# Fused attention and gated projection on eight cores: the stores of finished rows issued by GpSimd in place of SyncE

### What does this kernel compute?

```python
xn = layernorm(x)                                  # x: 4 x 2048 x 4096
q, k, v = xn @ Wq.T + bq, xn @ Wk.T + bk, xn @ Wv.T + bv   # 32 query heads, 16 key/value heads of 128
s = softmax(causal(q @ k.T) * SCALE) @ v
logits = xn @ router_W.T                           # 8 experts, best 2, softmax weights w_dense
base = xn @ base_W.T
inc = einsum(einsum(xn, lora_A) * w_dense, lora_B)
g = silu(base + inc * 2)
out = x + s * g
```

### Which lines change?

The function `store` moves from SyncE's program to GpSimd's. GpSimd issues each store at the same item of ORDER at which SyncE did, with the same wait (the addition of x has landed) and the same semaphore; the last two stores and the final wait for all stores move as well. SyncE is left with the constants at the start and the transposes.

```diff
@@ gpsimd_program
+            def store(s):
+                i, qb, _ = step_of(s)
+                f = base_no(i, qb)
+                E.wait_ge(sem["x_add%d" % (f % G)], 16 * (f // G + 1))
+                E.dma_start(out[i, 128 * qb:128 * qb + 128, :],
+                            gslot[f % G]).then_inc(sem["out_st%d" % (f % G)], 16)
+
             done = 0
             for it in ORDER:
                 if it[0] == "P":
...
+                elif it[0] == "O" and it[1] >= 4 and step_of(it[1])[2] == 0:
+                    store(it[1] - 2)
                 elif it[0] == "O" and step_of(it[1])[2] == 1:
...
                     E.wait_ge(sem["o_ev"], s + 1)
                     E.dma_start(gslot[f % G], xsel[i, 128 * qb:128 * qb + 128, :],
                                 accum_op=ALU.add).then_inc(sem["x_add%d" % (f % G)], 16)
+            store(NSTEP - 2)
+            store(NSTEP - 1)
+            for n in range(G):
+                E.wait_ge(sem["out_st%d" % n], 16 * len(range(n, NF, G)))
@@ sync_program
-            def store(s):
-                i, qb, _ = step_of(s)
-                f = base_no(i, qb)
-                E.wait_ge(sem["x_add%d" % (f % G)], 16 * (f // G + 1))
-                E.dma_start(out[i, 128 * qb:128 * qb + 128, :],
-                            gslot[f % G]).then_inc(sem["out_st%d" % (f % G)], 16)
-
             for it in ORDER:
                 if it[0] == "VT":
                     transpose_v(it[1], it[2])
-                elif it[0] == "O" and it[1] >= 4 and step_of(it[1])[2] == 0:
-                    store(it[1] - 2)
                 elif it[0] == "X":
...
-            store(NSTEP - 2)
-            store(NSTEP - 1)
-            for n in range(G):
-                E.wait_ge(sem["out_st%d" % n], 16 * len(range(n, NF, G)))
```

### What does the profiler show before the change?

How to read it: one execution, slowest core, us unless ns; L and a number is a source line. 1 busy time by engine, 2 the same in 40 slices (tenths; PEclk the granted TensorE clock), 3 DMA queues, 4 the chain that set the end, 5 groups by cost and what they waited for, 6 DMA issues and landing times.

```text
span 1732.8 us, 35498 instructions; the slowest of 8 cores (1721.5 to 1732.8 us)
## 1 busy us (share of the span) xinstructions
PE 1659.0 (96%) x11598; PEld 1022.8 (59%) x11784; DVE 734.2 (42%) x1671; ACT 553.7 (32%) x1072; POOL 259.6 (15%) x339
## 2 busy tenths in 40 slices
PE   4799999999999999999999999999999999999987
PEld 1333466665666566656666466665666566665666
DVE  0478744544343334333434334343434333333454
ACT  2355123333332232332232323232323223223433
POOL 2001101112111210130111211111111211112001
PEclk9999999999999999999999999999999999999999
DMA  9995526969665965696756956669655967669557
GB/s 152 173 173 68 60 44 97 117 98 133 100 87 89 132 95 86 100 123 91 111 87 88 138 90 93 95 101 121 99 85 90 135 86 106 89 87 143 87 91 120
DMA packets 443390, 180.24 MB, mean 104 GB/s; under 512 B 316368, under 2 KB 440400, under 8 KB 440656
## 3 DMA queue, kind: packets, MB, share of 16 engines
q0 software_dynamic: 115824, 85.55, 39.0%
q1 hardware_dynamic: 327392, 92.42, 32.2%
HBM read 154.35 MB, written 16.78 MB: 99 GB/s over the span
## 4 chain that ended last, share of the span: by engine, by line
PE 87%; DMA 7%; issue 3%; DVE 2%; ACT 1%; SPq 0%; another core or an unknown queue 0%; POOL 0%; DVEq 0%; ACTq 0%; POOLq 0%
PE pj L566 42%; PE pj L578 25%; PE Ob L746 6%; PE S L732 6%; DMA pp<-pp 4%; DMA ws<-w 2%; PE S L643 2%; PE S L566 1%; PE Ob L566 1%; DMA out<-gt 1%; PE pj L584 1%; DVE negm L897 1%; PE S L595 1%; ACT pp L1018 0%; SPq L1121 0%
## 5 line engine op out<-in xcount | busy, mean ns | idle before, releaser
L566 PE MATMUL pj<-xn,ws 128*128 128x512 bf16 x3755 | 868.5, 380 | 33.9 <-DMA ws<-w 27.8
L566 PEld LDWEIGHTS pj<-xn,ws 128*128 128x128 bf16 x3872 | 371.6, 98 | 445.7 <-issue 41.7
L1018 ACT ACTIVATE pp<-S,negm 128x1024 bf16<-128x1024 f32 (+2 forms) x378 | 323.5, 859 | 683.6 <-DVE negm L901 356.2
L578 PE MATMUL pj<-ws,xn 128*128 128x256 bf16 x4096 | 479.8, 273 | 2.5 <-DVE gt L907 2.4
L578 PEld LDWEIGHTS pj<-ws,xn 128*128 128x128 bf16 x4096 | 397.2, 98 | 67.1 <-issue 5.5
L897 DVE TENSOR_REDUCE negm<-S 128x1 f32<-128x1024 f32 (+2 forms) x378 | 342.1, 907 | 183.3 <-PE S L732 149.1
L1086 POOL DMA_DIRECT2D gt<-xsel x128 | 110.6, 864 | 838.5 <-DVE gt L925 729.4
L925 DVE SCALAR_TENSOR_TENSOR gt<-Ob,rcp,gt 128x128 f32<-128x128 f32 x256 | 89.8, 351 | 279.0 <-PE Ob L746 244.6
L746 PE MATMUL Ob<-vt,pp 128*128 128x128 bf16 x2176 | 164.6, 220 | 16.0 <-DVE gt L925 8.6
L746 PEld LDWEIGHTS Ob<-vt,pp 128*128 128x128 bf16 x2176 | 141.6, 98 | 62.5 <-issue 25.9
L907 DVE SCALAR_TENSOR_TENSOR gt<-gt,pj 128x256 f32<-128x256 f32 x128 | 53.9, 421 | 272.5 <-ACT gt L1028 272.4
(11 more groups left out here) (115 smaller groups left out, 477.5 us busy)
## 6 DMA issues: line engine op xcount, KB each, us to landing
ws<-wkqv POOLq DMA_DIRECT2D x112, 256.0 KB, 5.0
xn<-xb POOLq DMA_DIRECT2D x16, 1024.0 KB, 75.9
ws<-wf POOLq DMA_DIRECT2D x64, 256.0 KB, 8.2
gt<-xsel POOLq DMA_DIRECT2D x128, 128.0 KB, 4.3
out<-gt SPq DMA_DIRECT2D x128, 128.0 KB, 2.1
pp<-pp SPq DMA_TRANSPOSE x384, 3.8
ws<-w POOLq DMA_DIRECT2D x4, 1024.0 KB, 34.0
kT<-wkqv POOLq DMA_DIRECT2D x1, 512.0 KB, 121.7
```

Source lines behind the costliest of these rows:

```text
L566: m = nc.tensor.matmul(dst[:, :], w[:, 128 * ch:128 * ch + 128], xn[:, ts, ch, :], start=(k == 0 and no == 0), stop=(k == 3 and no == 7))
L578: m = nc.tensor.matmul(dst, xn[:, tb // 4, ch, 128 * (tb % 4):128 * (tb % 4) + 128], wfs[:, 256 * ch:256 * ch + 256], start=(ch == 0), sto ...
L1018: nc.scalar.activation(probs(n, k0, k1), scores(n)[:, 0:k1 - k0], AF.Exp, bias=negm[:, top:top + 1], scale=1.0, accum_out=rsum[:, c + h:c ...
```

### What were the times without the change?

| what | before |
|---|---|
| time, median of 3 runs | 1735.77 us (1734.1 to 2002.56) |
| profiled execution: its time, its span | 1734.36 us, 1732.8 us |
| TensorE busy | 1659.0 us, 96% |
| VectorE, ScalarE, GpSimd busy | 734.2, 553.7, 259.6 us |
| software DMA queue (issued by GpSimd) | 85.55 MB, 39.0% of 16 engines |
| hardware DMA queue (issued by SyncE) | 92.42 MB, 32.2% of 16 engines |
| granted TensorE clock of the cores | 0.993 to 0.998 of full speed |

### What was expected?

The prediction took TensorE, busy for 96% of the span, to bound the kernel; -2 (SyncE's gain) + 3 (late weight loads) + 1.5 (the end) gave about +2 us on 1735.77, hence 1738 us, range 1730 to 1752.

### Did it help?

Slower: a run takes 1.6% more time than it did.

The changed kernel takes 1765.53 us (median of 6 runs, 1759.28 at the least) beside 1737.64 us for the kernel before, run on the same chip. The ratio is 1.0155, with a 95% interval of 1.0129 to 1.0180: 27 us more, between 22 and 31.

What follows compares the result with a forecast made beforehand.

Steps and rivals of the forecast that it cites:

- TensorE bounds the kernel and hardly waits where the change acts: TensorE is busy for 96% of the span; its one large DMA wait is for the first weights at the start.
- What SyncE gains by 128 stores less: SyncE's queue of transposes without stores: 2 us expected back, at most the 7.2 us TensorE waits for transposed probabilities.
- GpSimd stands at the store until the addition has landed, and the weight loads behind it leave late: On GpSimd, a load can leave 5.2 us late against 3.0 us of slack; 3 us counted in all.
- the 4.3 us that the prediction took as the most: Longest time GpSimd was expected to stand at a store until the addition of x has landed.
- the sum: The forecast's terms added: -2 + 3 + 1.5, about +2 us on 1735.77.
- The forecast mechanism: Weight loads behind a store on GpSimd leave up to 5.2 us late, about 2 us too late for TensorE at worst.
- A store costs GpSimd 0.86 us: Issue time per store on GpSimd, taken as that of an addition: 110 us more, costing nothing alone.
- 1 to 2 us at the end, for a slower landing of the last store: At the kernel's end, GpSimd issues the last store, which lands more like the addition than in 2.1 us.
- The slower case, at 1771 us, by late base weights: A quarter of the 64 base-weight loads late, holding TensorE: 35 us; slower by over 2% was given 6%.
- its 6%: The chance the prediction gave to a kernel slower by over 2%.

### Why was the prediction wrong?

The prediction said 1738 us, in a range of 1730 to 1752; the kernel took 1765.53.

The main cause is the order inside GpSimd's program at six of the 128 stores. At the eleventh block of heads 1 to 6 the store now stands behind a base-weight load, and that load first waits for TensorE to free its buffer. The store is issued 7.0 us after its addition has landed, not 4.2, and ScalarE needs exactly that slot for the last block of the head; VectorE waits for ScalarE, and TensorE for VectorE. With these six stores alone moved to GpSimd the kernel took 1751.73 us beside 1735.28, 17 us more; with them and the last two put back on SyncE, and 120 left on GpSimd, it took 1742.03, 7 us more. In the changed kernel TensorE's gaps behind VectorE's product of attention and gate (L925) grew from 6.7 to 19.3 us in the mean of the cores, and TensorE ran 5.6 us longer at 1.2 GHz, which costs half of that.

- *TensorE bounds the kernel and hardly waits where the change acts.* Right as a reading, wrong as a safeguard. TensorE's waits before were short, but behind it stood ScalarE, which waited 33.3 us for stores in 5 places on the slowest core. Such a chain has little slack: ahead of the last gates of heads 1 to 6 ScalarE's idle time grew by 16.2 us in the mean of the cores, and 11.9 of them reached TensorE. The prediction looked at the waits of TensorE and not at those of the engines behind them.
- *What SyncE gains by 128 stores less is 2 us, and 7.2 at most.* No gain was seen. The gaps of TensorE for transposed probabilities grew from 6.8 to 10.5 us in the mean of the cores.
- *GpSimd stands at the store until the addition has landed, and the weight loads behind it leave late: 3 us.* This is the step that failed. GpSimd did stand there, 99.1 us in 50 places on the slowest core, and up to 6.5 us (the 4.3 us that the prediction took as the most is a median). Yet no weight load held TensorE, but for 0.4 us on one core. What was late was the store, where a load's wait for TensorE stands ahead of it, and for a late store and the slot that it keeps the sum had no term: with six such stores that path alone cost 17 us. The forecast mechanism does exist: with the stores placed ahead of the loads' waits GpSimd stood 8.05 us at one store, TensorE waited 14.4 us for weights in the mean of the cores, and the kernel was as slow, at a ratio of 1.0147.
- *A store costs GpSimd 0.86 us.* It costs 0.60 us, and it was nearly right that GpSimd's own time costs nothing: with 120 stores on it, and the six and the last two on SyncE, the mean span of the cores was 3.7 us longer than before, 1.0 of it at the end.
- *1 to 2 us at the end, for a slower landing of the last store.* Right in place, too small in size, and for another reason: the tail, from VectorE's last product to the end, grew from 6.1 to 12.1 us. The landing of a store was not the term. GpSimd's closing drain of 5.0 us had run beside the last stores and now follows them. With only the last two stores and the final wait moved, the tail was 10.6 us and the ratio 1.0025; with only these put back on SyncE, 7.1 us.
- *The slower case, at 1771 us, by late base weights.* It came near the time by luck: its mechanism did not occur, and its 6% was no estimate of what did.

The Trainium skill, page "DMA: Bandwidth & Descriptors", section "Issuing engines are not separate DMA queues", states that DMAs from ScalarE, SyncE and GpSimd run on the same 16 DMA engines and interleave, and that issuing from several engines only saves sequencer time. The traces agree as to the landing: close behind a weight load a store took a median 4.22 us when SyncE had issued it and 4.25 when GpSimd had. But the place in the issuing engine's program is not only a matter of issue time here: six stores behind a wait and a load cost 17 us. The same page, section "Two DMAs through the same engine are not ordered", says that within one queue of one DMA engine the descriptors start in order. No run here shows that this order made a store late, since behind a load the stores of the other queue were as late.

What stays open: by the times of the slowest core, the six stores (17 us, 13 to 21) and the end (4 us, 0 to 8) sum to 21 us, and the whole is 27 (22 to 31). By the mean span of the cores over the same runs the six cost 14.9 us, the end 4.3 and the 120 others 2.7, together 21.9 of 23.9 us. TensorE's gaps for transposed probabilities were 6.5 us with the six alone on GpSimd and 10.0 with the 120 others there, so the price of the 120 may lie in them; what makes them longer was not isolated.

### What carries over to other kernels?

When a DMA moves to another engine, write down what that engine's program waits for just ahead of it and just behind it: the DMA inherits the first and imposes its own wait on the second. Look up who waits for the DMA's buffer; where some engine already waits for it at all, even off the critical path, most of the lateness may be passed on (11.9 of 16.2 us here), while the 120 transfers for which hardly anyone waited cost 2.7 us together. And do not leave the last wait of a kernel to the engine with the longest closing drain.

### What did the runs show that I had not expected?

- The drain with which GpSimd closes its program is long and not constant: 5.1 us before, 5.0 after, 6.0 with the last two stores alone back on SyncE, 3.8 with these two alone on GpSimd; SyncE's was 0.4 us or less before and after.
- Gaps of 2 us cost more than their length, but not each time. In the body of the changed kernel's slowest core there are seven stretches of 3.4 us at 1.2 GHz, five of them beside gaps of 2.1 to 5.3 us, while gaps of 2.0 to 2.5 us at 972, 1174 and 1375 us have none. From the fastest core to the slowest there are 0, 2, 3, 2, 3, 4, 5 and 7. With the six stores alone on GpSimd such stretches took 10.2 us in the mean of the cores, with the six and the last two back on SyncE 3.4, and 5.5 before. The slowest and the fastest core after the change (span, mean granted clock):

```profile
core 3: 1761.9 us, clock 0.988
core 4: 1742.9 us, clock 0.993
```

  Core 4 has no such stretch in its body, in spite of gaps of 2.2, 2.3 and 2.8 us, and core 3 has seven, though ScalarE waited for stores on both (45.8 and 52.9 us); half of 7 x 3.4 us is 12 of the 19 us between them. In the kernel before, the cores lay between 1721.5 and 1732.8 us. Since the slowest core counts, the time grew by more than the mean span did.
